# Expert stages of a metaformer: gates spread by broadcast transfers, second layer in groups of four units

## The edit

The gates of an image are turned by one transpose, [128, 16 x 8], copied by ScalarE and stored to a small DRAM tensor. From there 16 (F0) or 8 (F1) transfers, each reading one row for 64 partitions, fill a double buffer `gate_bc` of all gates of an image. The PSUM bank of the spreading matmuls goes; `misc` is split into one bank for the next image's tokens and router (`x_bank`), and one for totals, gates and outputs (`y_bank`). In F0 normalisation starts at slot 0, from its own copy of the input; the search for the two best experts is cut into pieces in four slots. F0's second layer works on four units at a time, in both `o_bank` banks, and VectorE and GpSimd handle its result [128, 1024] in one operation, with one more addition that folds the halves.

```diff
-    ups, pps = 2 * units, 2 * pairs
+    ups, width = 2 * units, 512 * (4 // upp)
+    groups = units // 4
+    adds = groups - 1 + (not gelu)
...
-        at_turn, at_high, at_router, at_top, at_tanh, at_gates = 14, (15, 16), 18, 19, 22, 23
-        at_half, at_residual = 22, 24
+        at_turn, at_high, at_router, at_top, at_tanh, at_gates = 14, (15, 16), 18, (19, 19, 19, 19), 22, 23
+        at_half, at_residual, at_channels, at_last, at_last_residual, at_columns = 22, 24, 26, 6, 7, 28
     else:
-        at_sum, at_centre, at_square, at_variance, at_norm = 10, 10, 12, 14, 14
-        at_turn, at_high, at_router, at_top, at_tanh, at_gates = 18, (19, 21), 22, 23, 25, 26
-        at_half, at_residual = 24, 25
+        at_sum, at_centre, at_square, at_variance, at_norm = 0, 1, 3, 5, 6
+        at_turn, at_high, at_router, at_top, at_tanh, at_gates = 11, (12, 13), 15, (16, 17, 18, 19), 21, 22
+        at_half, at_residual, at_last, at_last_residual, at_columns = 24, 25, 8, 9, 27
...
-        gate_t = [sb(f"gate_t{q}", [64, 1024], F16) for q in range(2)]
+        gate_t = [sb(f"gate_t{q}", [8 * experts, 128]) for q in range(2)]
+        gate_bc = [sb(f"gate_bc{q}", [128, pairs, 1024]) for q in range(2)]
...
-        weighted = sb("weighted", [128, 2, 512])
-        total = sb("total", [128, 2, 512])
+        weighted = sb("weighted", [128, 2, width])
+        total = sb("total", [128, 2, width])
         h_bank, o_bank = psum("h_bank", [128, 4, 512]), psum("o_bank", [128, 2, 512])
-        bc_bank, misc = psum("bc_bank", [128, 512]), psum("misc", [128, 512])
+        x_bank, y_bank = psum("x_bank", [128, 512]), psum("y_bank", [128, 512])
...
+            def load_x_ln(n, q):
+                at_least(sp, centred_ready, n - 1)
+                sp.dma_start(x_ln[q][:, :], x_rows[n]).then_inc(x_ln_in[q], 16)
+
+            def store_gates(n, q):
+                sp.wait_ge(gate_ready, n + 1)
+                sp.dma_start(gate_rows[q].rearrange("e (g t) -> (e g) t", g=8), gate_t[q][:, :]).then_inc(gates_out[q], 16)
+
+            def spread_gates(n, q, half):
+
+                sp.wait_ge(gates_out[q], half * 16 + 16)
+                at_least(sp, weighted_ready, n * 2 * groups - 2 * groups)
+                for k in range(pairs):
+                    for e in range(2):
+                        src = gate_rows[q][2 * k + e:2 * k + e + 1, :].to_broadcast([64, 1024])
+                        sp.dma_start(gate_bc[q][64 * e:64 * e + 64, k, :], src).then_inc(gates_in[k * upp // 4], 16)
...
+                if left:
+                    store_gates(i + 1, 1 - q)
+                    spread_gates(i + 1, 1 - q, half + q)
...
-            def add_pair(i, kk):
-
-                c, k = kk // pairs % 2, kk % pairs
-                chunk = i * 2 + kk // pairs
+            def add_group(i, g):
+
+                c, k = g // groups % 2, g % groups
+                chunk = i * 2 + g // groups
                 if k:
-                    pool.wait_ge(weighted_ready, i * pps + kk + 1)
-                    at_least(pool, added, chunk * (pairs - 1) + k - 1)
+                    pool.wait_ge(weighted_ready, i * 2 * groups + g + 1)
+                    at_least(pool, added, chunk * adds + k - 1)
                     nc.gpsimd.tensor_tensor(total[:, c, :], total[:, c, :], weighted[:, k % 2, :], ALU.add
                                             ).then_inc(added, 1)
+                if k == groups - 1 and not gelu:
+                    pool.wait_ge(added, chunk * adds + k)
+                    nc.gpsimd.tensor_tensor(total[:, c, 0:512], total[:, c, 0:512], total[:, c, 512:1024], ALU.add
...
+            def gate_columns(n, q, half):
+                act.wait_ge(gates_turned, n + 1)
+                at_least(act, gates_out[q], half * 16)
+                nc.scalar.activation(gate_t[q][:, :], y_bank[0:8 * experts, 0:128], ACT.Copy).then_inc(gate_ready, 1)
...
-            def spread_gates(i, kk):
-                act.wait_ge(bc_mm, i * pps + kk + 1)
-                at_least(act, weighted_ready, i * pps + kk - 3)
-                nc.scalar.activation(gate_bc[:, kk % 4, :], bc_bank[:, :], ACT.Copy).then_inc(bc_ready, 1)
...
+            def find_first(n):
+                step = in_turn(n, gate_steps - 15)
...
+            def without_first(n):
+                step = in_turn(n, gate_steps - 11)
+                step(tt(best[:, :, :], scored[:, :, :], per_token(place, experts), ALU.is_equal))
+                step(nc.vector.scalar_tensor_tensor(rest[:, :, :], best[:, :, :], -3e38, logits[:, :, :],
+                                                    ALU.mult, ALU.add))
...
+            def find_second(n):
+                step = in_turn(n, gate_steps - 8)
...
-            def weigh(i, kk):
-
-                c, k = kk // pairs % 2, kk % pairs
-                chunk = i * 2 + kk // pairs
-                dve.wait_ge(o_ready, i * pps + kk + 1)
-                dve.wait_ge(bc_ready, i * pps + kk + 1)
+            def weigh(i, q, g):
+
+                c, k = g // groups % 2, g % groups
+                chunk = i * 2 + g // groups
+                dve.wait_ge(o_ready, i * 2 * groups + g + 1)
+                if c == 0:
+                    dve.wait_ge(gates_in[k], (i + 1) * 32 * (4 // upp))
...
-                    ins = nc.vector.scalar_tensor_tensor(dst, o_bank[:, kk % 2, :], b2[:, k:k + 1],
-                                                         gate_bc[:, kk % 4, :], ALU.add, ALU.mult)
+                    ins = nc.vector.scalar_tensor_tensor(dst, o_bank[:, g % 2, :], b2[:, k:k + 1],
+                                                         gate_bc[q][:, k, c * 512:c * 512 + 512], ALU.add, ALU.mult)
                 else:
-                    ins = nc.vector.tensor_tensor(dst, o_bank[:, kk % 2, :], gate_bc[:, kk % 4, :], ALU.mult)
+                    ins = nc.vector.tensor_tensor(dst.rearrange("p (k t) -> p k t", k=2), o_bank[:, :, :],
+                                                  gate_bc[q][:, 2 * k:2 * k + 2, c * 512:c * 512 + 512], ALU.mult)
                 ins.then_inc(weighted_ready, 1)
...
-                for u in range(8 if tail else ups):
+                for u in range(10 if tail else ups):
                     if not gelu and not tail:
                         unit(i, u)
-                    k = u - (upp + 2)
-                    if k % upp == 0 and not (first if k < 0 else tail):
-                        weigh(i, k // upp)
-                    if u == 7 and not first:
+                    k = u - 6
+                    if k % 4 == 0 and k < 0 and not first:
+                        weigh(i - 1, 1 - q, 2 * groups + k // 4)
+                    if k % 4 == 0 and k >= 0 and not tail:
+                        weigh(i, q, k // 4)
+                    if u == at_last_residual and not first:
...
-                        if u == at_top:
-                            find_top(i + 1)
+                        if u == at_top[0]:
+                            read_logits(i + 1)
+                        if u == at_top[1]:
+                            find_first(i + 1)
+                        if u == at_top[2]:
+                            without_first(i + 1)
+                        if u == at_top[3]:
+                            find_second(i + 1)
...
-            def turn_gates(n, r, i):
+            def turn_gates(n, i):
                 pe.wait_ge(gates_ready, n + 1)
-                if r:
-                    pe.wait_ge(gate_ready, n * 2 + 1)
-                elif gelu:
-                    at_least(pe, y_t_ready, i * 2 + 1)
-                else:
-                    at_least(pe, y_ready, i * 2 + 1)
-                for g in range(4):
-                    last = nc.tensor.transpose(misc[0:32, g * 128:g * 128 + 128], gates[:, r * 4 + g, :],
-                                               identity[:, :])
-                last.then_inc(gates_turned, 1)
-
-            def spread_gates(i, q, kk):
-                c, k = kk // pairs, kk % pairs
-                pe.wait_ge(gate_ready, i * 2 + c + 1)
-                at_least(pe, bc_ready, i * pps + kk)
-                nc.tensor.matmul(bc_bank[:, :], pair_rows[:, k, :], gate_t[q][:, c * 512:c * 512 + 512],
-                                 start=True, stop=True).then_inc(bc_mm, 1)
+                at_least(pe, y_bank_read, i * 2 + 1)
+                nc.tensor.transpose(y_bank[:, 0:128], gates[:, :, :].rearrange("p e g -> p (e g)"), identity[:, :]
...
-            def outputs(i, kk):
-
-                pe.wait_ge(hidden_ready, i * ups + (kk + 1) * upp)
-                at_least(pe, weighted_ready, i * pps + kk - 1)
-                for n in range(upp):
-                    u = kk * upp + n
-                    e = n % 2
-                    last = nc.tensor.matmul(o_bank[64 * e:64 * e + 64, kk % 2, :], w_out[:, column(u), :],
-                                            hidden[:, u % ring, :], start=n < 2, stop=n >= upp - 2)
+            def outputs(i, g):
+
```

(107 more changed lines are left out.)

121 lines of the change are left out of this document (52 added, 69 removed).

## What the kernel has to compute

```python
# F0: 16 experts, hidden 128
logits = jnp.einsum('bsd,de->bse', x, gate_w) + gate_b
probs = jax.nn.softmax(logits, axis=-1)
top_probs, top_idx = jax.lax.top_k(probs, 2)
top_probs = top_probs / jnp.sum(top_probs, axis=-1, keepdims=True)
dispatch = jnp.sum(jax.nn.one_hot(top_idx, n_experts, dtype=x.dtype) * top_probs[..., None], axis=-2)
h1 = jnp.einsum('bsd,edh->bseh', x, w1)
h2 = jnp.einsum('bsd,edh->bseh', x, w2)
hidden = jax.nn.silu(h1) * h2
expert_out = jnp.einsum('bseh,eho->bseo', hidden, w3)
return jnp.einsum('bseo,bse->bso', expert_out, dispatch)
...
# F1: 8 experts, hidden 256
h = jax.nn.gelu(jnp.einsum('end,edh->enh', xe, W1) + b1[:, None, :], approximate=False)
y = jnp.einsum('enh,ehd->end', h, W2) + b2[:, None, :]
y_tok = jnp.transpose(y, (1, 0, 2))
sel = jnp.take_along_axis(y_tok, top_idx[:, :, None], axis=1)
out = (weights[:, :, None] * sel).sum(axis=1)
```

## Where the time went without the edit

| | |
|---|---|
| time, median of 3 runs | 4328.51 us (4327.48 to 4328.82) |
| the profiled execution | 4326.91 us, span 4325.0 us |
| TensorE (PE) busy | 3974.4 us, 92% |
| VectorE (DVE) busy | 2772.7 us, 64% |
| ScalarE (ACT) busy | 2233.4 us, 52% |
| GpSimd (POOL) busy | 1667.8 us, 39% |
| F0, 1000 to 2000 us: PE, DVE, ACT busy | 962.59, 742.69, 538.98 us |
| F1, 3300 to 4200 us: PE, DVE, ACT busy | 891.02, 418.78, 664.67 us |
| matmuls that spread gates (all 768) | 297.6 us busy |

### Its profile

How to read it: one execution, slowest core, us unless ns; L and a number is a source line. 1 busy time by engine, 2 the same in 40 slices (tenths; PEclk the granted TensorE clock), 3 DMA queues, 4 the chain that set the end, 5 groups by cost and what they waited for, 6 DMA issues and landing times. The chain is left out here.

```text
span 4325.0 us, 90960 instructions
## 1 busy us (share of the span) xinstructions
PE 3974.4 (92%) x28768; PEld 1522.7 (35%) x28768; DVE 2772.7 (64%) x5233; ACT 2233.4 (52%) x3949; POOL 1667.8 (39%) x1730
## 2 busy tenths in 40 slices
PE   5788886999999999999999959999699999999999
PEld 3444442333333333333333324444333333333333
DVE  6888885777777777777777646666444444444443
ACT  2333334555555555555555523223277777777776
POOL 3334332333343433333433333333244444444443
PEclk9999998999999999999999979999899999999999
DMA  1111111000000000000000057777400000000000
GB/s 64 41 39 43 37 39 37 11 11 10 10 10 10 10 10 10 10 9 7 10 10 11 8 101 120 117 119 114 92 15 23 23 22 23 22 21 18 22 22 11
DMA packets 171243, 145.30 MB, mean 34 GB/s; under 512 B 117456, under 2 KB 118416, under 8 KB 170320
## 3 DMA queue, kind: packets, MB, share of 16 engines
q1 hardware_dynamic: 166352, 134.11, 14.8%
q10 hardware_dynamic: 4608, 8.39, 0.7%
HBM read 99.75 MB, written 42.68 MB: 33 GB/s over the span
## 5 line engine op out<-in xcount | busy, mean ns | idle before, releaser
L287 POOL TENSOR_TENSOR F_total<-F_total,F_weighted 128x512 f32<-128x512 f32 x640 | 812.0, 1269 | 1670.1 <-DVE F_weighted L505 1101.9
L630 PE MATMUL F_h_bank<-F_xs,F_w_hi 128*128 128x512 f16 x3072 | 1177.1, 383 | 34.0 <-DVE F_hidden L485 33.0
L631 PE MATMUL F_h_bank<-F_xs,F_w_lo 128*128 128x512 f16 x3072 | 1165.7, 379 | 0.0
L641 PE MATMUL F_o_bank<-F_hidden,F_w_out 128*64 128x512 f32 x4096 | 1048.2, 611 | 8.5 <-ACT F_hidden L350 7.5
L485 DVE TENSOR_TENSOR F_hidden<-F_silu,F_h_bank 128x512 f32<-128x512 f32 x1024 | 697.9, 684 | 441.1 <-ACT F_silu L354 433.4
L350 ACT ACTIVATE F_hidden<-F_h_bank,F_b 128x512 f32<-128x512 f32 x1024 | 674.8, 689 | 270.6 <-PE F_h_bank L631 261.0
L354 ACT ACTIVATE F_silu<-F_h_bank 128x512 f32<-128x512 f32 x1024 | 609.7, 597 | 284.0 <-PE F_h_bank L631 283.4
L342 ACT ACTIVATE F_gate_bc<-F_bc_bank 128x512 f32<-128x512 f32 x768 | 457.8, 596 | 489.7 <-PE F_bc_bank L619 445.7
L630 PEld LDWEIGHTS F_h_bank<-F_xs,F_w_hi 128*128 128x128 f16 x3072 | 298.3, 97 | 600.8 <-issue 193.7
L1441 DVE TENSOR_TENSOR C_products<-C_y_bank,C_t 128x512 f32<-128x512 f32 x512 | 318.1, 684 | 222.8 <-PE C_y_bank L1503 222.8
L641 PEld LDWEIGHTS F_o_bank<-F_hidden,F_w_out 128*64 128x64 f32 x4096 | 225.6, 135 | 483.6 <-issue 387.0
(11 more groups left out here) (165 smaller groups left out, 4216.1 us busy)
## 6 DMA issues: line engine op xcount, KB each, us to landing
C_windows<-padded SPq DMA_DIRECT2D x256, 152.0 KB, 5.7
A_x_cm<-in_x SPq DMA_DIRECT2D x64, 128.0 KB, 2.7
A_x_half<-in_x SPq DMA_DIRECT2D x64, 128.0 KB, 2.7
rows<-A_out SPq DMA_DIRECT2D x32, 256.0 KB, 2.0
F_x<-rows SPq DMA_DIRECT2D x32, 256.0 KB, 2.9
rows<-F_y SPq DMA_DIRECT2D x32, 256.0 KB, 2.9
C_x<-rows ACTq DMA_DIRECT2D x32, 256.0 KB, 4.0
padded<-C_part SPq DMA_DIRECT2D x256, 32.0 KB, 2.1
```

The costliest lines, as they stand in the source:

```text
L287: nc.gpsimd.tensor_tensor(total[:, c, :], total[:, c, :], weighted[:, k % 2, :], ALU.add).then_inc(added, 1)
L630: nc.tensor.matmul(dst, w_hi[m][:, w:w + 128], cols, start=True, stop=False)
L631: nc.tensor.matmul(dst, w_lo[m][:, w:w + 128], cols, start=False, stop=True).then_inc(h2_ready if m else h1_ready, 1)
L641: last = nc.tensor.matmul(o_bank[64 * e:64 * e + 64, kk % 2, :], w_out[:, column(u), :], hidden[:, u % ring, :], start=n < 2, stop=n >= up ...
```

## A guess before measuring

Both expert stages were taken as bound by TensorE, by different margins. From 4328 us, minus 95 in the stage with gelu, plus 38 in the one without, came 4271, stated as 4270 us, range 4190 to 4355.

## Timing with the edit

New time over old: 1.0112, so slower.

The changed kernel took 4376.61 us (median of 4, 4375.57 to 4377.13), against 4327.99 us for the kernel before (4 runs, 4326.61 to 4328.82). The ratio is 1.0112 with a 95% interval of 1.0095 to 1.0130: 48.6 us slower.

A forecast was written before the change was run, and what follows sets the result against it.

The forecast's parts named there:

- What leaves TensorE: Both expert stages: gate-spreading matmuls of 0.32 us, 16 or 8 per image, and seven of eight gate transposes, about 1 us.
- The stage with gelu: Second expert stage: 3.5 us less TensorE work per image, partly taken back by gelu waits; 3.0 us net, 95 over 32 images.
- The broadcasts: Gate transfers of 2 to 4 MB per image have over half an image of time and should hide.
- The cycle of a group of four units: First stage: fourth unit starts near 3.9 us, not 2.6; cycle about 6.7 us against 6.5 for two pairs.
- two gate chains on VectorE: First stage: add about 3.7 us per image; transposes and router give back little more; stage nets 1.2 per image, 38 in all.
- The strongest way to slower: First stage: VectorE's bursts cost 5 us per image instead of 1.2, giving 4390 us; chance of slower overall 0.20.

## Review

### Why the prediction was wrong

I forecast 4270 us, faster, and the kernel took 4376.6, 1.1% slower than before and above the range of 4190 to 4355.

The main cause of the slowdown is that one piece of the search for the best two experts runs on VectorE beside GpSimd's addition of the weighted outputs, which the change made twice as wide (2.36 us instead of 1.27), in a slot where TensorE waits for VectorE's hidden tile. The VectorE operations are held until GpSimd's end: a mask took 2.33 us instead of 0.29 and a subtraction 0.86 instead of 0.17. TensorE then waited 4.48 us in one place on 31 of the 32 images, where a group without the search waits 0.69, and worked the next outputs in 2.96 us instead of 1.94, at a granted clock that had fallen (0.62 over that stretch). Running the same operations just ahead of the weighing, clear of the addition, took the kernel from 4376.6 to 4287.6 us, under the 4328.0 of the kernel before; moving two pieces by a slot or two, away from the addition and into slots where TensorE works outputs, took it to 4197.5. No run narrowed the addition in its place, so what its double width costs by itself is read from the rows and not measured.

Point by point:

- What leaves TensorE was right in kind: its busy time fell by 247 us.
- The stage with gelu was to win 95 us and won 75 (1174.1 to 1099.2). The mechanism held; the term was a quarter too large. How the missing 20 us divide between matmul, transposes and waits for gelu no run isolated.
- The broadcasts were to hide, and did: of all weighings one waited for them, 0.9 us.
- The cycle of a group of four units, whose outputs are worked together, was put at 6.7 us, with a weighing of 1.2 us and a fourth unit at 3.9; measured were 6.58, 1.22 and 3.74. That step held.
- The group of four was compared only with two pairs of units that still carry the matmuls that spread gates, 6.5 us. Without them two pairs take 5.68 us against 6.58. A kernel with pairs and broadcast transfers, and with one piece of the search moved, took 4168.7 us, where fours with the same piece moved took 4262.6. But fours with two pieces moved took 4197.5, so 65 of those 94 us went with a second move that the pairs did not have; how much grouping costs by itself stays open.
- The step that failed is the one on VectorE in the first stage (the one without gelu): "two gate chains on VectorE, one with an operation of 1.25 us, add about 3.7 us per image", which router and transposes were to give back and a little more, so that 1.2 us per image were left with the longer cycles. The second piece of the search alone, which takes about 1.2 us when GpSimd is idle, took 3.9 us (1500.60 to 1504.46), more than the 3.7 that were meant for both chains. That stage lost 115 us instead of 38, or 3.6 us per image instead of 1.2. The row was in sight: an operation of 1.25 us whose equals take 0.29 is one that is held, and the traces show it beside an addition of 1.26 us. In the changed kernel, with no addition beside it, that same operation took 0.29 us. I took 1.25 us for its length and did not ask what happens when the addition doubles and the chain moves next to it.
- The clock was left out. In the stage without gelu its mean fell from 1.00 to 0.96; after the waits of 4.48 us, one unit and the outputs took 1.6 and 2.6 us longer in turn, 66 us in 31 images. The waits themselves were 3.8 us longer than in other groups, 117 us in 31 images (4.48 less the 0.69 of a group without the search); the sum, 183 us, is near the 175 that this stage won when both pieces were moved. With them moved the clock was back at 1.00. No run held the clock alone, so its share is an estimate from the rows.
- The strongest way to slower was VectorE's bursts, 5 us per image in the first stage and 4390 us in all. It named the right engine, and the measured 3.6 us and 4376.6 us are not far from it, but it gave no mechanism by which the bursts would grow, and the range stopped short of it at 4355.

The Trainium skill states the rule in "SBUF — State Buffer", section "Who interferes with whom": a VectorE instruction with two SBUF inputs contends with a GpSimd instruction that reads SBUF, and the later one is blocked until the other ends. The traces agree: the mask, the subtraction and, with the pieces moved, the first operations of the next piece, all with both inputs in SBUF and begun after GpSimd's instruction, ended 0.01 to 0.15 us after it; the reduction with one input (0.29 us), and the bias addition and the hidden product that read PSUM (0.28 and 0.68 us), were not held. The Trainium skill, "TensorE: Matmul & The Clock Gate", "Part 1: The HAM clock gate", has an idle TensorE return to 1.2 GHz; the falls around the 31 waits of 4.48 us agree with it. In these runs shorter waits were followed by falls as well: with one piece moved, 12 of the waits of 1.98 us were.

### What to carry to other kernels

Price a VectorE chain by what GpSimd runs beside it. Where the same operation shows two durations and the long one equals GpSimd's instruction, it is held, and widening GpSimd's work lengthens it; put such chains where the bound engine doesn't wait for VectorE, or ahead of the operation that releases GpSimd. Grouping work on the bound engine also lengthens the run that its buffers must cover: over two buffers a group of four took 6.58 us and two pairs 5.68. Compare such groupings only when the holds are gone from both; here they were not, and the 94 us between the two kernels (4262.6 and 4168.7) fell to 29 when one more piece was moved out of GpSimd's way in the kernel with fours.

### What was not expected of the hardware

The involution has the same instructions in all six kernels, and took 555.4 to 555.7 us in two of them and 565.4 to 568.7 in four. The extra time lies in two or three images near each end of the stage, which took up to 21.7 us where most took 17.4. There TensorE waited 1.0 to 2.6 us six times in the changed kernel, 10.3 us in all, ahead of the matmuls that read the window tiles (`C_windows`); in the kernel before three such waits came to 2.7 us. The granted clock was at its lower level for 6.8 to 8.8 us of the stage in the four slower kernels and for 0.4 and 1.3 us in the other two, which at half the rate is at most about 4 us. In the comparison of pairs with fours 11.2 of the 94 us are this. What ends these waits the profile does not show, and why four kernels have them stays open.
